# Graph attention over 16 graphs on one core: mask comparison to ScalarE, normalization to GpSimd, the first two graphs' clamps and sums to VectorE

## The chip, the cores and the metric

The kernel runs on one core of a Trainium2 chip. The metric is the device time of one execution in microseconds (us), the median of three runs; less is better. The core has five engines that work side by side and wait for each other by semaphores: TensorE (PE in the rows; its weight loads are PEld), VectorE (DVE), ScalarE (ACT), GpSimd (POOL) and SyncE (SP), whose queue issues most DMAs here.

## What is computed

The program is a chain of four residual layers over 16 graphs of 512 nodes with 128 features. The change is in the first, masked attention; the other three (a mixture of experts, a relational graph layer, a second mixture of experts) keep their code.

```python
x = x + gnn(layernorm(x), adj, ...)     # the layer that the change touches
x = x + ffn(layernorm(x), ...)          # 8 experts, top 2
x = x + relational(layernorm(x), adj, ...)
x = x + ffn2(layernorm(x), ...)         # 8 experts, top 2

# inside gnn
allowed = (adj > 0) | (swapaxes(adj, 1, 2) > 0) | eye
scores  = where(allowed, q @ k.T, -inf)           # 8 heads of 16
ctx     = softmax(scores) @ v
```

## The kernel before

`attend` computes q, k, v and the masked attention. Its unit of work is half a graph's heads (a *unit*, 4 heads; 32 units for 16 graphs). All engines run the same outer loop `for it in range(-5, 32)` with an inner `for kt in range(4)`, each its own part of it, in the order in which the code is written; nothing reorders it. In step `it` TensorE takes the second pass of unit `it` (scores by key, mask added, exponentials on ScalarE, product with v) and, between its pieces, the first pass of unit `it + 2` (scores by query, of which VectorE takes the masked row maxima). A graph `b` is prepared two steps ahead of its units: in step `2b - 5` (`first_of`) its adjacency is turned on TensorE in kt 1 and 2 and its normalized rows are turned in kt 3; in step `2b - 4` (`second_of`) q, k and v are projected, and q and k go to DRAM as a high and a low part, from where SyncE loads them as a unit's operands (`load_unit`, `store_parts`). The first units can therefore start only when graphs 0 and 1 are prepared: in step -3 TensorE turns the rows of graph 1, and right behind that, in step -2, come the first scores of unit 0.

Preparing a graph needs, on GpSimd before the change and in this order: `norm(b)` (from the variance that VectorE computed, eight 128x4 operations, lines 404 to 418, for the factor and the shift of each row), `mask(b)` (line 389 adds the clamped adjacency and its transpose, line 391 turns the sum into 0 or -1e30, line 393 opens the diagonal), `clamp(b + 2)` (line 373, int32 adjacency to bfloat16 between 0 and 5), and `split(b)` (lines 426 to 432, an expert's weights for a later layer, with `load_pack` at 381). Ahead of the loop GpSimd also writes the constants (lines 435 to 445), runs `clamp(0)`, and in graph 0's turn `clamp(1)`. ScalarE copies the transposed adjacency (line 487), writes the normalized rows (`normed`, line 496), copies the turned rows (line 503), writes the high part (line 509) and takes the exponentials (line 468). VectorE takes the variance (lines 566, 569), the low part (line 573), the row maxima (line 554) and `look` (line 589, a running maximum of the adjacency). SyncE's `store_rows(b)` stores the normalized rows, then issues the loads of a later x and of the adjacency of graph b + 2 (line 291). `clamp(b + 2)` writes the buffer that `look(b)` and `mask(b)` read, and waits for both:

```python
pool.wait_ge(adj_in[b % 2], 16 * (b // 2 + 1))
if b >= 2:
    pool.wait_ge(adjT_ps, 2 * b - 2)
    pool.wait_ge(merged, b - 1)
    pool.wait_ge(seen, b - 1)
```

Of the kernel before, what the change touches and what calls it, by code (L numbers as in the profile page):

```python
# [213 lines left out]
def attend(nc, x, adj, wqkv, bqkv, identf, identb, xn_d, qk_d, adjT_d, ctx_d, many, packs):  # L214
# [3 lines left out]
    with ExitStack() as c:  # L218
# [9 lines left out]
        noteye = sb("noteye", [P, P], BF16)  # L228
# [3 lines left out]
        r, s, minus = sb("r", [P, 2, NT], F32), sb("s", [P, NT], F32), sb("minus", [P, 2, NT], F32)  # L232
# [23 lines left out]
        weights_in, scaled, ones, cleared = sem("weights_in"), sem("scaled"), sem("ones"), sem("cleared")  # L256
        x_in, adj_in, adj_cast = many_of("x_in", WAYS), many_of("adj_in", 2), sem("adj_cast")
        ln_own, var_ready, root_own, norm_ready, xn_ready, xn_out = sem("ln_own"), sem("var_ready"), sem("root_own"), sem("norm_ready"), sem("xn_ready"), many_of("xn_out", 2)
        adjT_ps, adjT_sb, adjT_out = sem("adjT_ps"), sem("adjT_sb"), many_of("adjT_out", 2)
        merged, closed, nm_ready, seen = sem("merged"), sem("closed"), sem("nm_ready"), sem("seen")  # L260
# [26 lines left out]
        with nc.Block() as block:  # L287
# [77 lines left out]
            def _(pool):  # L365
# [29 lines left out]
                def norm(b):  # L395

                    h, n = b % 2, 7 * b
                    pool.wait_ge(var_ready, b + 1)
                    if b >= 2:
                        pool.wait_ge(xn_ready, b - 1)  # L400
                    if b >= 1:
                        pool.wait_ge(norm_ready, b)
                    mean, var, inv = mv[:, h, :, 0], mv[:, h, :, 1], r[:, h]
                    nc.gpsimd.tensor_scalar(spread[:], var, EPS, None, ALU.add).then_inc(root_own, 1)
                    pool.wait_ge(root_own, n + 1)
                    nc.gpsimd.tensor_tensor(inv, spread[:], root[:], ALU.pow).then_inc(root_own, 1)
                    pool.wait_ge(root_own, n + 2)
                    nc.gpsimd.tensor_tensor(s[:], inv, inv, ALU.mult).then_inc(root_own, 1)
                    pool.wait_ge(root_own, n + 3)
                    nc.gpsimd.tensor_tensor(s[:], s[:], spread[:], ALU.mult).then_inc(root_own, 1)  # L410
                    pool.wait_ge(root_own, n + 4)
                    nc.gpsimd.tensor_scalar(s[:], s[:], -0.5, 1.5, ALU.mult, ALU.add).then_inc(root_own, 1)
                    pool.wait_ge(root_own, n + 5)
                    nc.gpsimd.tensor_tensor(inv, inv, s[:], ALU.mult).then_inc(root_own, 1)
# [19 lines left out]
                for k in range(AHEAD):  # L434
                    nc.gpsimd.memset(ks[k][:].bitcast(F32), 1.0).then_inc(ones, 1)
                nc.gpsimd.memset(noteye[:], 1.0).then_inc(cleared, 1)
                nc.gpsimd.memset(root[:], -0.5).then_inc(cleared, 1)
                nc.gpsimd.memset(va[:], 0.0).then_inc(cleared, 1)
                nc.gpsimd.memset(kinds[:], 0.0).then_inc(cleared, 1)
                clamp(0)  # L440
                nc.gpsimd.memset(nothing[:], 0.0).then_inc(cleared, 1)
                pool.wait_ge(cleared, 5)
                nc.gpsimd.affine_select(out=noteye[:], in_=noteye[:], compare_op=ALU.not_equal, fill=0.0,
                                        base=0, pattern=[[-1, P]], channel_multiplier=1).then_inc(cleared, 1)
                nc.gpsimd.memset(va[:, :, :, :, HD:HD + 1], 1.0).then_inc(cleared, 1)
                load_pack(0)
                pool.wait_ge(cleared, 7)
# [14 lines left out]
            def _(act):  # L462
# [52 lines left out]
                act.wait_ge(scaled, 3)  # L515
                for it in range(FIRST, UNITS):
# [1639 lines left out]
```

## Time and profile before

| | |
|---|---|
| median of three runs | 1984.96 us (1984.53 to 1987.58) |
| the profiled execution | 1987.07 us, of which 1985.3 us are the span of its instructions |
| busy in the span | PE 70%, PEld 41%, DVE 61%, ACT 49%, POOL 59% |
| attention layer | from the start to about 652 us of the span |

The times in the rows count from the start of the span. The profiled execution is one of its own, 1.8 us longer than its span and 0.1% longer than the median. The busy shares are means over five stages with different limits; what the change is worth has to be read from the attention layer, and there from its start and its steady part apart.

### The profile page before, as it was taken

Reading aid. Unit: us, or ns where it says so; the run is one execution under the profiler, and the core shown is the slowest. Engines: PE = TensorE matmul, PEld = TensorE weight load, DVE = VectorE, ACT = ScalarE, POOL = GpSimd, SP = SyncE. Lnnn points to the kernel's source line nnn. Section 1 sums busy time; section 2 is a strip of 40 time slices with the busy share of each in tenths; the row PEclk is TensorE's granted clock in tenths of the full one; section 3 lists DMA queues with packets and bytes.
Section 4 is the critical chain, followed back from the end, with each engine's and each line's share of the span. In section 5 each row is a group of like instructions: output and inputs, shape, how many; then the busy total and the mean of one; then the engine's idle time right before and its main releaser. Section 6 shows DMA issues by size and latency. Waiting matters only on the chain. (4 is left out here: it accounts for less than half of the span.)

```text
span 1985.3 us, 30666 instructions
## 1 busy us (share of the span) xinstructions
PE 1388.1 (70%) x7629; PEld 823.0 (41%) x7629; DVE 1215.6 (61%) x4477; ACT 970.9 (49%) x1877; POOL 1163.9 (59%) x1035
## 2 busy tenths in 40 slices
PE   1599989999999377667714877526575509999940
PEld 1234334334334244444413555414343407777730
DVE  1567667676674147676653776445766516777747
ACT  1166667666666235333403655324444307887730
POOL 9887787888840325565643777712655633666640
PEclk9599999999999588787857999766666759999975
DMA  5566667767641412321224665352541145666639
GB/s 164 150 196 187 183 182 196 222 202 207 192 142 38 130 56 84 99 91 47 62 95 139 205 199 183 113 167 77 158 139 60 62 146 198 228 237 234 225 105 292
DMA packets 214192, 302.41 MB, mean 152 GB/s; under 512 B 23984, under 2 KB 132528, under 8 KB 209072
## 3 DMA queue, kind: packets, MB, share of 16 engines
q1 hardware_dynamic: 190000, 244.55, 40.5%
q0 software_dynamic: 24064, 56.47, 8.6%
q8 instruction: 42, 0.69, 0.1%
q14 instruction: 86, 0.70, 0.1%
HBM read 186.52 MB, written 114.15 MB: 151 GB/s over the span
## 5 line engine op out<-in xcount | busy, mean ns | idle before, releaser
L1470 POOL DMA_INDIRECT y_d<-e_ys,e_goal x312 | 328.6, 1053 | 208.7 <-DVE e_ys L1538 124.7
L554 DVE CUSTOM_DVE_ANT_0 a_junk<-a_s,a_nm 128x512 bf16<-128x512 f32 x512 | 329.3, 686 | 193.2 <-PE a_s L632 189.0
L468 ACT ACTIVATE a_pt<-a_s 128x512 f32<-128x512 f32 x512 | 279.3, 603 | 158.9 <-PE a_s L653 156.8
L632 PE MATMUL a_s<-a_ks,a_qs 48*128 48x512 f32 x512 | 190.9, 567 | 50.0 <-DVE a_parts L573 27.0
L1577 ACT ACTIVATE e_h_high<-e_ps_h,e_pack 128x512 fp32r<-128x512 f32 x234 | 163.6, 699 | 87.6 <-PE e_ps_h L1614 87.6
L1522 DVE TENSOR_TENSOR e_h_low<-e_h_full,e_h_high 128x512 fp32r<-128x512 f32 x234 | 162.7, 696 | 71.3 <-ACT e_h_full L1578 71.2
L810 POOL DMA_INDIRECT xs_d<-f_xo,f_rslot_i x128 | 123.5, 965 | 80.9 <-DVE f_rslot_i L914 40.9
L1578 ACT ACTIVATE e_h_full<-e_ps_h,e_pack 128x512 f32<-128x512 f32 x234 | 164.1, 701 | 0.0
L810 POOL DMA_INDIRECT xs_d<-g_xo,g_rslot_i x128 | 123.6, 966 | 48.5 <-issue 44.6
L642 PE MATMUL a_s<-a_qs,a_ks 49*128 49x512 f32 x512 | 150.5, 541 | 0.0
L653 PE MATMUL a_s<-a_nm,identb 64*128 64x512 bf16 x512 | 129.9, 391 | 0.5
L391 POOL TENSOR_SCALAR a_nm<-a_nm 128x2048 bf16<-128x2048 bf16 x16 | 126.4, 7899 | 1.4
L663 PE MATMUL a_ps_c<-a_pt,a_va 128*32 128x512 f32 x1024 | 123.5, 598 | 0.0
L632 PEld LDWEIGHTS a_s<-a_ks,a_qs 48*128 48x128 f32 x512 | 74.3, 199 | 101.0 <-DVE a_mx L554 40.3
L373 POOL TENSOR_SCALAR a_adj_b<-a_adj_i 128x2048 bf16<-128x2048 int32 x16 | 113.4, 7090 | 3.8 <-DMA a_adj_i<-adj 2.6
L1583 ACT ACTIVATE e_yT<-e_ps_y,e_pack 128x512 f32<-128x512 f32 x78 | 53.9, 691 | 116.8 <-PE e_ps_y L1614 116.8
L1606 PE MATMUL e_ps_x<-identf,e_xs 128*128 128x128 f32 x312 | 49.3, 282 | 87.4 <-DMA e_xs<-xs_d 87.4
L647 PE MATMUL a_s<-a_nm,identb 64*128 64x512 bf16 x512 | 110.2, 392 | 0.0
L1612 PE MATMUL e_ps_h<-e_xT,e_pack 128*128 128x512 f32 x234 | 102.0, 436 | 9.6 <-DVE e_xT L1517 5.0
L1823 POOL TENSOR_TENSOR g_part<-g_rest,g_part 128x128 bf16<-128x128 f32 x64 | 31.1, 490 | 118.6 <-ACT g_part L1861 117.1
L1612 PE MATMUL e_ps_y<-e_h_high,e_pack 128*128 128x512 f32 x234 | 99.8, 426 | 0.0
L389 POOL TENSOR_TENSOR a_nm<-a_adj_b,a_adjT 128x2048 bf16<-128x2048 bf16 x16 | 65.2, 4076 | 57.6 <-issue 51.1
(301 smaller groups left out, 3284.6 us busy)
## 6 DMA issues: line engine op xcount, KB each, us to landing
e_pack<-split_d SPq DMA_DIRECT2D x39, 1026.5 KB, 5.4
qk_d<-a_parts SPq DMA_DIRECT2D x96, 256.0 KB, 3.1
e_xs<-xs_d SPq DMA_DIRECT2D x78, 260.0 KB, 4.7
e_pack<-split_d SPq DMA_DIRECT2D x39, 513.5 KB, 3.8
a_adj_i<-adj SPq DMA_DIRECT2D x16, 1024.0 KB
a_qs<-qk_d SPq DMA_DIRECT2D x64, 192.0 KB, 5.9
a_ks<-qk_d SPq DMA_DIRECT2D x64, 192.0 KB, 6.5
adjT_d<-a_adjT SPq DMA_DIRECT2D x16, 512.0 KB, 10.2
```

What stands on the lines that cost most here:

```text
L391: nc.gpsimd.tensor_scalar(mask_of(b), mask_of(b), 0.0, NEG, ALU.is_le, ALU.mult).then_inc(closed, 1)
L468: nc.scalar.activation(pt[:, m], s2[hh][:], ACT.Exp).then_inc(exp_done, 1)
L554: nc.vector.tensor_tensor_reduce(out=junk[:, n % 4], in0=s1[bank["scores", u, j]][:], in1=mask_of(u // GROUPS)[:, qt], scale=1.0, scalar=- ...
L632: nc.tensor.matmul(take(at)[:], strip(qs[k], hh, SCORE, slice(qt * P, (qt + 1) * P)), strip(ks[k], hh, SCORE, slice(0, N)), start=True, st ...
L642: nc.tensor.matmul(s2[hh][:], strip(ks[k], hh, SCORE + 1, slice(kt * P, (kt + 1) * P)), strip(qs[k], hh, SCORE + 1, slice(0, N)), start=Tr ...
L653: nc.tensor.matmul(s2[hh][:], identb[other], mask_of(u // GROUPS)[other, kt], start=False, stop=True).then_inc(s2_ps, 1)
L810: self.nc.gpsimd.indirect_dma_start(self.xs_d, bass.IndirectOffsetOnAxis(self.slot_i[:, h, k, t:t + 1], 0), rows[:, t], None).then_inc(sel ...
L1470: g.indirect_dma_start(y_d, bass.IndirectOffsetOnAxis(goal[:, h, t:t + 1], 0), ys[:, h, t], None).then_inc(y_out[h], 16)
L1522: v.tensor_tensor(h_low[:, h, f], h_full[:, h, f], h_high[:, h, f].bitcast(F32), ALU.subtract).then_inc(low_sb, 1)
L1577: nc.scalar.activation(h_high[:, h, f], ps_h[n % 4][:], func, bias=bias)
L1578: nc.scalar.activation(h_full[:, h, f], ps_h[n % 4][:], func, bias=bias).then_inc(h_sb, 1)
L1612: nc.tensor.matmul(out, high, rows[0], start=start, stop=False)
```

## The change

The work of three operations changes engine, and the constants of the start with them. The order on TensorE stays as it was.

- **Comparison.** Line 391 goes. The diagonal is now added (identity added to the sum) instead of multiplied, and `closed(b)` on ScalarE makes the mask in one ACTIVATE over 128x2048: relu(1e30 - 1e30 * sum), that is 1e30 where nothing connects and 0 elsewhere. The maximum on VectorE subtracts it, and TensorE adds it through a negated identity (`eye_less`). `closed(b)` stands in step `2b - 4`, behind the exponentials of kt 3.
- **Normalization.** `normed` on ScalarE goes. `norm(b)` on GpSimd writes the normalized rows itself, with two 128x512 operations (subtract the mean, multiply by the factor); the two 128x4 operations for the shift go.
- **First two graphs.** `clamp(0)`, `clamp(1)`, `mask(0)` and `mask(1)` run on VectorE, as do the memsets of `va`, `kinds` and the `ks` buffers, and the variance of graph 0 is taken ahead of VectorE's loop.

```diff
@@ GpSimd: mask and norm
-                    nc.gpsimd.tensor_scalar(mask_of(b), mask_of(b), 0.0, NEG, ALU.is_le, ALU.mult).then_inc(closed, 1)
-                    pool.wait_ge(closed, b + 1)
-                    nc.gpsimd.tensor_tensor(diagonal_of(b), diagonal_of(b), wide(noteye[:], [P, NT, P]), ALU.mult).then_inc(nm_ready, 1)
+                    nc.gpsimd.tensor_tensor(diagonal_of(b), diagonal_of(b), wide(identb[:], [P, NT, P]), ALU.add).then_inc(opened, 1)
...
+                    nc.gpsimd.tensor_tensor(xn[:, h], x_raw[:, b % WAYS], mean.broadcast_to(each), ALU.subtract).then_inc(root_own, 1)
...
-                    nc.gpsimd.tensor_tensor(minus[:, h], mean, inv, ALU.mult).then_inc(root_own, 1)
-                    pool.wait_ge(root_own, n + 7)
-                    nc.gpsimd.tensor_scalar(minus[:, h], minus[:, h], -1.0, None, ALU.mult).then_inc(norm_ready, 1)
+                    nc.gpsimd.tensor_tensor(xn[:, h], xn[:, h], r[:].rearrange("p (t o) -> p t o", o=1).broadcast_to(each), ALU.mult).then_inc(xn_ready, 1)
@@ GpSimd: the loop
                 for b in range(B):
-                    norm(b)
-                    if b == 0:
-                        clamp(1)
-                    mask(b)
+                    if b > 0:
+                        norm(b)
+                    if b >= 2:
+                        mask(b)
@@ ScalarE
-                def normed(b):
...
-                        ins = nc.scalar.activation(xn[:, h, t], x_raw[:, b % WAYS, t], ACT.Identity, bias=minus[:, h, t:t + 1], scale=r[:, h, t:t + 1])
+                def closed(b):
+
+                    act.wait_ge(opened, b + 1)
+                    at = mask_of(b).rearrange("p t n -> p (t n)")
+                    nc.scalar.activation(at, at, ACT.Relu, bias=far[:], scale=NEG).then_inc(nm_ready, 1)
@@ VectorE ahead of its loop
+                for k in range(2):
+                    nc.vector.memset(ks[k][:].bitcast(F32), 1.0).then_inc(ones, 1)
+                norm(0)
+                clamp(0)
+                nc.vector.memset(va[:], 0.0).then_inc(cleared, 1)
...
+                clamp(1)
+                for k in range(2, AHEAD):
+                    nc.vector.memset(ks[k][:].bitcast(F32), 1.0).then_inc(ones, 1)
...
+                        if kt == 2 and first_of(it) in (0, 1):
+                            mask(first_of(it))
```

How the instructions stand on an engine, before and now. On GpSimd, from the end of `norm(0)` to the split of the first weights, before (L416 and L418 end `norm(0)`, the first L373 is `clamp(1)`, the next three rows are `mask(0)`, the second L373 is `clamp(2)`):

```order
L416 TENSOR_TENSOR a_minus<-a_mv,a_r 128x4
L418 TENSOR_SCALAR a_minus<-a_minus 128x4
L373 TENSOR_SCALAR a_adj_b<-a_adj_i 128x2048
L389 TENSOR_TENSOR a_nm<-a_adj_b,a_adjT 128x2048
L391 TENSOR_SCALAR a_nm<-a_nm 128x2048
L393 TENSOR_TENSOR a_nm<-a_nm,a_noteye 128x4x128
L373 TENSOR_SCALAR a_adj_b<-a_adj_i 128x2048
L381 DMA a_w_raw<-pack 128x515
L426 TENSOR_TENSOR a_w_high<-a_w_raw,a_nothing 128x512
```

and now the same stretch on GpSimd, with the line numbers of the changed kernel (L374 is `clamp(2)`, L405 begins `norm(1)`):

```order
L416 TENSOR_TENSOR a_r<-a_r,a_s 128x4
L418 TENSOR_TENSOR a_xn<-a_xn,a_r 128x512
L382 DMA a_w_raw<-pack 128x515
L442 MEMSET a_nothing 128x1024
L374 TENSOR_SCALAR a_adj_b<-a_adj_i 128x2048
L382 DMA a_w_raw<-pack 128x515
L426 TENSOR_TENSOR a_w_high<-a_w_raw,a_nothing 128x512
L428 TENSOR_TENSOR a_w_low<-a_w_raw,a_w_high 128x512
L430 DMA split_d<-a_w_high 128x512
L431 DMA split_d<-a_w_low 128x512
L432 DMA split_d<-a_w_raw 128x3
L405 TENSOR_SCALAR a_spread<-a_mv 128x4
```

Between the norms of graphs 0 and 1 GpSimd has lost `clamp(1)` and the whole of `mask(0)`; `clamp(2)` and the first split are left.

On VectorE, its first work before (variance, `look(0)`, the two low parts, v):

```order
L566 BN_STATS a_stats<-a_x_raw 128x6 x4
L569 BN_AGGR a_mv<-a_stats 128x2 x4
L589 TENSOR_TENSOR a_kinds<-a_kinds,a_adj_b 128x2048
L573 SCALAR_TENSOR_TENSOR a_parts<-a_s_0,a_bias,a_parts 128x512
L573 SCALAR_TENSOR_TENSOR a_parts<-a_s_1,a_bias,a_parts 128x512
```

and now (L589 is the clamp, L595 and L597 are `mask(0)`, L584 is `look(0)`):

```order
L561 BN_STATS a_stats<-a_x_raw 128x6 x4
L564 BN_AGGR a_mv<-a_stats 128x2 x4
L589 TENSOR_SCALAR a_adj_b<-a_adj_i 128x2048
L603 MEMSET a_va 128x4096
L605 MEMSET a_va 128x128
L606 MEMSET a_kinds 128x1024
L589 TENSOR_SCALAR a_adj_b<-a_adj_i 128x2048
L610 MEMSET a_ks 128x1024 x2
L595 TENSOR_TENSOR a_nm<-a_adj_b,a_adjT 128x2048
L597 TENSOR_TENSOR a_nm<-a_nm,identb 128x4x128
L584 TENSOR_TENSOR a_kinds<-a_kinds,a_adj_b 128x2048
L568 SCALAR_TENSOR_TENSOR a_parts<-a_s_0,a_bias,a_parts 128x512
```

Two clamps, five memsets and `mask(0)` now stand between the variance of graph 0 and its low parts.

On ScalarE, the preparation of graph 0 before:

```order
L487 COPY a_adjT<-a_s_0 128x1024
L487 COPY a_adjT<-a_s_1 128x1024
L496 ACTIVATE a_xn<-a_x_raw,a_minus,a_r 128x128 x4
L503 COPY a_xT<-a_s_2 128x512
L509 ACTIVATE a_parts<-a_s_0,a_bias 128x512
L509 ACTIVATE a_parts<-a_s_1,a_bias 128x512
```

and now:

```order
L483 COPY a_adjT<-a_s_0 128x1024
L483 COPY a_adjT<-a_s_1 128x1024
L495 COPY a_xT<-a_s_2 128x512
L501 ACTIVATE a_parts<-a_s_0,a_bias 128x512
L501 ACTIVATE a_parts<-a_s_1,a_bias 128x512
L489 ACTIVATE a_nm<-a_nm,a_far 128x2048
```

The four small ACTIVATEs are gone from their place ahead of the turned rows, and one large one stands behind the high parts.

## Rows read from the trace of the kernel before

**Rows 1.** Windows of 40 us: length, busy us per engine, TensorE clock, DMA, GB/s.
```profile
40.00:80.00 40.00, 12.93 (x25) 5.00 (x25) 10.23 (x30) 3.61 (x7) 36.12 (x21) 0.51 0.48 137
360.00:400.00 40.00, 36.23 (x255) 15.09 (x254) 26.47 (x81) 25.71 (x49) 34.10 (x19) 1.00 0.67 198
```

**Rows 2.** Waits, 0 to 640 us: total us, times, longest us.
```profile
ACT a_pt L468 <- PE a_s L653: 152.7, 166, 2.3
PE a_s L685 <- ACT a_xn L496: 35.6, 3, 28.4
```

**Rows 3.** Timeline of GpSimd, 0 to 75 us: start, length, then line and tiles.
```profile
6.16 3.51 POOL L438 MEMSET a_va<- 128x4096 f32 x1
21.93 1.02 POOL L404 TENSOR_SCALAR a_spread<-a_mv 128x4 f32<-128x4 f32 x1 [1.06 <-DVE a_mv L569]
25.90 7.09 POOL L373 TENSOR_SCALAR a_adj_b<-a_adj_i 128x2048 bf16<-128x2048 int32 x1
37.21 7.98 POOL L391 TENSOR_SCALAR a_nm<-a_nm 128x2048 bf16<-128x2048 bf16 x1
46.51 7.08 POOL L373 TENSOR_SCALAR a_adj_b<-a_adj_i 128x2048 bf16<-128x2048 int32 x1
58.96 0.23 POOL L404 TENSOR_SCALAR a_spread<-a_mv 128x4 f32<-128x4 f32 x1
61.51 0.20 POOL L416 TENSOR_TENSOR a_minus<-a_mv,a_r 128x4 f32<-128x4 f32 x1
66.15 7.09 POOL L391 TENSOR_SCALAR a_nm<-a_nm 128x2048 bf16<-128x2048 bf16 x1
```

**Rows 4.** Timeline of VectorE, SyncE's queue and ScalarE, 20 to 65 us.
```profile
20.45 0.87 DVE L566 BATCH_NORM_STATS2 a_stats<-a_x_raw 128x6 f32<-128x128 f32 x4 [20.45 <-POOL a_va L445]
21.65 1.20 DVE L589 TENSOR_TENSOR a_kinds<-a_kinds,a_adj_b 128x2048 bf16<-128x2048 bf16 x1
33.88 0.75 DVE L573 SCALAR_TENSOR_TENSOR a_parts<-a_s,a_bias,a_parts 128x512 fp32r<-128x512 f32 x1 [0.96 <-ACT a_parts L509]
36.34 1.87 DVE L589 TENSOR_TENSOR a_kinds<-a_kinds,a_adj_b 128x2048 bf16<-128x2048 bf16 x1
42.54 0.80 SPq L324 DMA_DIRECT2D a_qs<-qk_d  x2
62.08 1.65 ACT L496 ACTIVATE a_xn<-a_x_raw,a_minus,a_r 128x128 f32<-128x128 f32 x4 [25.34 <-POOL a_minus L418]
```

**Rows 5.** First load of x (issue, landing); fourth adjacency: issue, and GpSimd's clamp.
```profile
2.91 0.50 SPq L294 DMA_DIRECT2D a_x_raw<-x  x1
DMA to landing us min/median/max: 5.9/5.9/5.9
64.75 0.55 SPq L291 DMA_DIRECT2D a_adj_i<-adj  x1
76.91 7.09 POOL L373 TENSOR_SCALAR a_adj_b<-a_adj_i 128x2048 bf16<-128x2048 int32 x1 [2.42 <-DMA a_adj_i<-adj]
```

**Rows 6.** Groups by shape: count, busy us, mean ns of one, idle before.
```profile
L426 POOL TENSOR_TENSOR a_w_high<-a_w_raw,a_nothing 128x512 fp32r<-128x512 f32 x8 | 10.3, 1286 | 0.2
L1908 DVE TENSOR_SCALAR g_mask<-g_aT 128x2048 bf16<-128x2048 bf16 x16 | 11.1, 694 | 0.3
L554 DVE CUSTOM_DVE_ANT_0 a_junk<-a_s,a_nm 128x512 bf16<-128x512 f32 x512 | 329.3, 686 | 193.2 <-PE a_s L632 189.0 <-DVE a_mx L554 0.2
```

**Rows 7.** Page, DMA issues: count, KB each, median us to landing.
```profile
a_ks<-qk_d SPq DMA_DIRECT2D x64, 192.0 KB, 6.5
```

**Rows 8.** Timeline of ScalarE, TensorE and GpSimd in the steady part, 329 to 347 us.
```profile
329.72 1.09 ACT L468 ACTIVATE a_pt<-a_s 128x512 f32<-128x512 f32 x2 [0.97 <-PE a_s L653]
335.92 0.51 PE L642 MATMUL a_s<-a_qs,a_ks 49*128 49x512 f32 x2
336.44 0.23 POOL L404 TENSOR_SCALAR a_spread<-a_mv 128x4 f32<-128x4 f32 x1 [0.27 <-DVE a_mv L569]
346.55 0.63 PE L685 MATMUL a_s<-identf,a_xn 128*128 128x128 f32 x4
```

More of the change, by code:

```diff
@@ L432, in split @@
                     nc.gpsimd.dma_start(out[:, 2 * wide_:2 * wide_ + hc + 1], raw[:, wide_:wide_ + hc + 1]).then_inc(w_gone, 16)
[L434 to L445, printed above, removed]
+                nc.gpsimd.memset(root[:], -0.5).then_inc(pool_consts, 1)
+                nc.gpsimd.memset(eye_less[:], 0.0).then_inc(pool_consts, 1)
+                nc.gpsimd.memset(far[:], -NEG).then_inc(pool_consts, 1)
+                pool.wait_ge(pool_consts, 3)
+                nc.gpsimd.affine_select(out=eye_less[:], in_=eye_less[:], compare_op=ALU.not_equal, fill=-1.0,
+                                        base=0, pattern=[[-1, P]], channel_multiplier=1).then_inc(pool_consts, 1)
+                norm(0)
                 load_pack(0)
[L447 removed]
+                nc.gpsimd.memset(nothing[:], 0.0).then_inc(pool_consts, 1)
+                pool.wait_ge(pool_consts, 5)
                 for b in range(B):
[L449 to L452 removed]
+                    if b > 0:
+                        norm(b)
+                    if b >= 2:
+                        mask(b)
                     if b + 2 < B:
@@ L534, in _ @@
                                 turned_x(b, ps)
-                            if kt == 2:
-                                normed(b)
-                        elif second_of(it) is not None and kt < 3:
-                            high(second_of(it), kt - 1, s1[bank["work", it, kt]])
+                        elif second_of(it) is not None:
+                            b = second_of(it)
+                            if kt < 3:
+                                high(b, kt - 1, s1[bank["work", it, kt]])
+                            else:
+                                closed(b)
                 result(UNITS - 1)
@@ L589, in look, with clamp, mask @@
                     nc.vector.tensor_tensor(kinds[:], kinds[:], adj_b[:, b % 2].rearrange("p t m -> p (t m)"), ALU.max).then_inc(seen, 1)
+                def clamp(b):
+                    dve.wait_ge(adj_in[b % 2], 16)
+                    nc.vector.tensor_scalar(adj_b[:, b % 2], adj_i[:, b % 2], 0.0, 5.0, ALU.max, ALU.min).then_inc(adj_cast, 1)
+                def mask(b):
+                    dve.wait_ge(adj_cast, b + 1)
+                    dve.wait_ge(adjT_sb, 2 * b + 2)
+                    nc.vector.tensor_tensor(mask_of(b), adj_b[:, b % 2], adjT[:, b % 2], ALU.add).then_inc(merged, 1)
+                    dve.wait_ge(merged, b + 1)
+                    nc.vector.tensor_tensor(diagonal_of(b), diagonal_of(b), wide(identb[:], [P, NT, P]), ALU.add).then_inc(opened, 1)
+                for k in range(2):
+                    nc.vector.memset(ks[k][:].bitcast(F32), 1.0).then_inc(ones, 1)
+                norm(0)
+                clamp(0)
+                nc.vector.memset(va[:], 0.0).then_inc(cleared, 1)
+                dve.wait_ge(cleared, 1)
+                nc.vector.memset(va[:, :, :, :, HD:HD + 1], 1.0).then_inc(cleared, 1)
+                nc.vector.memset(kinds[:], 0.0).then_inc(cleared, 1)
+                dve.wait_ge(cleared, 3)
+                clamp(1)
+                for k in range(2, AHEAD):
+                    nc.vector.memset(ks[k][:].bitcast(F32), 1.0).then_inc(ones, 1)
                 dve.wait_ge(weights_in, 48)
                 dve.wait_ge(scaled, 3)
-                dve.wait_ge(cleared, 7)
                 for it in range(FIRST, UNITS):
```

54 lines of the change are left out of this document (26 added, 28 removed).

## The prediction

> **What bounds the kernel now.** I read the windows of 40 us first. Between 40 and 80 us TensorE is busy for 12.9 of 40 us and GpSimd for 36.1; between 360 and 400 us TensorE has 36.2 and GpSimd 34.1 [rows 1]. So the attention layer has a start in which GpSimd is the full engine, and a long steady part in which TensorE is. The waits say the same: ScalarE's exponentials wait 166 times for TensorE, never over 2.3 us, while TensorE waits only 3 times for the normalized rows, but once for 28.4 us [rows 2]. A regular stall would stand there 16 times; this is a stall of the start.
>
> The timeline of GpSimd shows whose turn it was. Graph 0's norm begins at 21.93 us, because the variance on VectorE was held until 20.45 by GpSimd's own constants and its first clamp [rows 3, 4]. Then come `clamp(1)` at 25.90, the three operations of `mask(0)`, and `clamp(2)` at 46.51; then, from 53.6 to 58.96 us, the first split; only then `norm(1)` [rows 3]. ScalarE, idle for 25.3 us, writes the rows of graph 1 from 62.08 to 63.73 us [rows 4], TensorE turns them, and the first scores follow. Unit 0's operands were not what it waited for: their load was issued at 42.54 [rows 4] and such a load lands in 6.5 us [rows 6, 7], near 50 us. So 63.7 us is the time to compare: whatever brings the rows of graph 1 forward brings the rest forward, until something else is last.
>
> **The change, step by step.** *The new chain to the rows of graph 1.* x of graph 0 lands at 2.91 + 5.9 = 8.8 us [rows 5]. The variance takes 21.65 - 20.45 = 1.2 us [rows 4], so it is known at 10.0 us.
>
> On VectorE there follow, ahead of anything that others need from it, `clamp(0)`, memsets, `clamp(1)`, `mask(0)`, `look(0)`. The trace has no clamp from int32 on VectorE. Its nearest rows are the same operation on 16-bit data, 0.69 us, and an operation at 0.686 us for 512 columns, four of which make 2.7 us [rows 6]; I take 1.4, since the operation is the same and only the input is twice as wide. It has no VectorE memset either: GpSimd writes 4096 columns in 3.5 us [rows 3], VectorE at 0.686 per 512 would need 5.5 [rows 6]; I take 4.4 for that one, in the middle, and by the same proportion 1.3 for the two small ones and 2.3 for the two of 1024. `mask(0)` is a sum of 128x2048 at 1.2 us (21.65) to 1.87 (36.34) [rows 4] and a quarter of that for the diagonal, 1.7 together; `look(0)` is 1.2. Sum: 1.4 + 4.4 + 1.3 + 1.4 + 2.3 + 1.7 + 1.2 = 13.7, so VectorE has looked at 23.7 us. With all low ends it is 20.4, with all high ends 29.6.
>
> The Trainium skill (VectorE: DVE Perf Modes, sections on zero memsets and on the perf-mode tier table) gives a memset one cycle per element and tensor_scalar on 4-byte data 1.23 us for 2048 elements; its 693 ns for 16-bit data is the trace's 694. By it, as an estimate, the sum would be 13.0 in place of 13.7, which would change nothing, since the adjacency below lands later than that.
>
> GpSimd's `norm(b)` becomes longer: from 58.96 to 62.08 it was 3.1 us, of which the last two operations (from 61.51) took 0.57 and go [rows 3, 4]; two operations of 128x512 come, at 1.29 us like the split's [rows 6] and 0.08 of gap: 3.1 - 0.6 + 2.7 = 5.3 us. That they read a broadcast operand is in no row of this shape; from below they are worth 1.29, from above I allow twice that, since it is one more stream to step. The first call costs 0.8 more (1.02 against 0.23 us) [rows 3]. So the rows of graph 0 are there at 10.0 + 6.1 = 16.1 us. SyncE stores them, loads an x, and issues the adjacency of graph 2 one microsecond later (63.73 to 64.75 before) [rows 4, 5], at 17.1. The same load took 64.75 to 76.9 = 12.1 us in the busy stretch [rows 5]; the quieter first x took 5.9. Here the queues are nearly empty: 7, so 24.1 us.
>
> `clamp(2)` needs both that load and `look(0)`: it starts at 24.2 us. It takes 7.1 us [rows 3]. VectorE's `mask(1)` and `look(1)` fall into it, and such pairs show in the trace: GpSimd's comparison took 7.98 us beside VectorE's `look` of 1.87, and 7.09 us without [rows 3, 4]. I add one such 0.9 (bounds 0 and 2.9, the full length of those operations): 32.2. Behind it stand a load and a split, 53.59 to 58.96 = 5.4 us [rows 3]: 37.6. `norm(1)` adds 5.3: the rows of graph 1 are there at **42.9 us, against 63.7: 20.8 us** earlier.
>
> *What could be last instead.* VectorE's two low parts of graph 0 now stand behind that queue: 23.7 + 1.5 = 25.2 us. From the end of the second one (34.63) to the issue of unit 0's load (42.54) it took 7.9 us [rows 4], so 33.1 us, plus four issues (1.7) and 6.5 to land [rows 4, 7]: 41.3. That is 1.6 us under the 42.9: the cover is thin, but the 7.9 held a contest with the adjacency of graph 2, which now is over by then. `closed(0)` on ScalarE follows `mask(0)` at about 23 us and takes some 2 us; the first maximum needs it behind the rows of graph 1.
>
> *From there on* the order on TensorE is that of before, at the same halved clock (0.51 in the window [rows 1]), since TensorE is idle ahead of it in either kernel. `norm(2)` waited for VectorE and for the split in front of it, which start from a load that moves with the rest. So 20.8 us is carried through.
>
> *The steady part.* GpSimd loses 7.9 us of comparison per graph and gains 2.2: it was not the bound, so this is worth nothing there. ScalarE loses four small ACTIVATEs (1.65 us [rows 4]) and gains one over 2048 columns. A pair of exponentials, 1024 columns, is 1.09 us [rows 8], so 2.2 us. It stands behind the exponentials of kt 3, which end at 330.81; it ends at 333.0, the next pair runs until 334.1, and TensorE comes for those banks at 335.92 [rows 8]: hidden with 1.8 us to spare, by TensorE's products with v in kt 0. The normalized rows are done 5.3 us after GpSimd's start at 336.44, at 341.7, and TensorE takes them at 346.55 [rows 8]: 4.8 us to spare. The subtraction in the maximum, the negated identity and the wait of VectorE's variance on the rows of two graphs earlier cost nothing that a row would show.
>
> **Sum.** 1985.3 - 20.8 = 1964.5 us of span, 1987.07 - 20.8 = 1966.3 us for the profiled execution. That one lies 0.1% over the median shown, so the median is 1984.96 - 20.8 = **1964.2 us**.
>
> **The rivals.** *VectorE holds GpSimd up.* `clamp(0)` starts at the moment in which `norm(0)` does, and `mask(1)` and `look(1)` run beside `clamp(2)`. If each delays GpSimd for its full length, 1.4 us come on the rows of graph 0 (and so on the adjacency's load) and 2.0 more on `clamp(2)`: 17.4 us of gain, 1967.6. For it speaks the pair 7.98 and 7.09; against it that GpSimd lost 0.9 to an operation of 1.87. The Trainium skill (SBUF — State Buffer, Who interferes with whom) has VectorE instructions with two SBUF inputs, and those in a 2-port mode, shut GpSimd out for the whole instruction; the trace agrees that they disturb each other, not that it is in full.
>
> *The start is held by slow ends.* If the adjacency takes 12 us again, or VectorE's queue has its high ends and the broadcast operations their double price, `clamp(2)` starts at 29.4 and the gain is 11 to 15 us: 1970 to 1974.
>
> *Slower: the comparison is not hidden on ScalarE.* Fourteen graphs are prepared under running exponentials. If none of the 2.2 us had cover, they would cost 31 us and the time would be 1995. It decides from 20.8 / 14 = 1.5 us per graph beyond the 1.8 of cover, that is from an ACTIVATE of about 5.5 us, or from a sum that GpSimd delivers so late. Against it: 34.1 of 40 us on GpSimd become less, and the sum is ready a whole step before ScalarE asks.
>
> *No gain.* Unit 0's operands or another load of the start land no sooner than at 60 us: about 1983. It would take twice the time of every load above.
>
> *More gain.* ScalarE's 1.65 us leave kt 2, where the next exponentials follow at once. If half a microsecond per graph of that reached TensorE, 7 us more: 1957. Against it: TensorE's transposes at 346.55 show no idle time ahead of them [rows 8].
>
> **How the numbers follow.** A difference of 0.2%, 4 us, is about what a measurement of this kernel can tell from none. I give the forecast (1961.5 to 1966.5) 0.62, VectorE holding GpSimd up 0.16, slow ends 0.10, more gain 0.05, no gain 0.03, slower 0.04. The first three and a little of the fifth lie within 1960 to 1973: with the low ends of every term the chain gives 40.8 and 1962.1, and the spread of the runs shown (0.15%) is added there. Faster: 0.62 + 0.16 + 0.10 + 0.05 = 0.93; same 0.03; slower 0.04.
>
> **What the profile will show.** If right: `clamp(2)` on GpSimd starts near 24 us, the multiply of graph 1's rows ends near 43, the first exponentials some 21 us earlier, and from there the same distances as before; the large ACTIVATE on ScalarE near 2.2 us, and no new wait of TensorE for it. Wrong would be: a `look(0)` that ends past 27 us, an adjacency landing past 27, a wait of VectorE's maxima on unit 0's load, or a steady step of TensorE that has grown.

## The result and the profile after

| kernel | median us (range, runs) | ratio to before (95% interval) |
|---|---|---|
| before | 1984.74 (1976.87 to 1987.58, 4) | |
| changed | 1960.53 (1957.54 to 1963.35, 4) | 0.9868 (0.984 to 0.9897) |

The ratio is a gain of 26.2 us (20.4 to 31.8) on 1984.96, or 1958.8 us; 20.8 and 1964.2 were forecast, and 1960 was the low end of the range. The profiled execution took 1963.35 us, its span 1961.6. The windows that answer to [rows 1], in the same columns:

```profile
40.00:80.00 40.00, 30.48 (x85) 14.19 (x85) 27.98 (x81) 7.81 (x10) 24.10 (x23) 0.50 0.71 207
360.00:400.00 40.00, 36.34 (x253) 16.05 (x256) 29.25 (x88) 26.92 (x49) 28.23 (x19) 1.00 0.73 220
```

TensorE does 30.5 us of work in the first window, where it did 12.9. In the steady window it does what it did, and GpSimd has 5.9 us less to do. The waits between 0 and 640 us (total, times, longest), which answer to [rows 2]:

```profile
ACT a_pt L464 <- PE a_s L674: 152.1, 166, 2.3
POOL a_adj_b L374 <- DMA a_adj_i<-adj: 39.3, 9, 11.4
PE a_s L706 <- POOL a_xn L418: 19.5, 2, 17.0
```

The exponentials wait as often and as long as before. The long wait of TensorE for normalized rows shrank from 28.4 to 17.0 us. New is how long GpSimd's clamp waits for its load: 39.3 us in nine waits. In the kernel before it was 2.6 us in two, one of which stands in [rows 5]:

```profile
POOL a_adj_b L373 <- DMA a_adj_i<-adj: 2.6, 2, 2.4
```

The timeline of the start, 2 to 50 us, has the whole chain:

```profile
10.12 1.19 DVE L589 TENSOR_SCALAR a_adj_b<-a_adj_i 128x2048 bf16<-128x2048 int32 x1
...
12.11 3.47 DVE L603 MEMSET a_va<- 128x4096 f32 x1 [0.80 <-issue]
...
14.76 1.04 POOL L418 TENSOR_TENSOR a_xn<-a_xn,a_r 128x512 f32<-128x512 f32 x1
...
16.81 0.56 SPq L292 DMA_DIRECT2D a_adj_i<-adj  x1
17.01 1.60 DVE L589 TENSOR_SCALAR a_adj_b<-a_adj_i 128x2048 bf16<-128x2048 int32 x1
...
22.21 1.22 DVE L584 TENSOR_TENSOR a_kinds<-a_kinds,a_adj_b 128x2048 bf16<-128x2048 bf16 x1
...
23.34 1.40 DVE L568 SCALAR_TENSOR_TENSOR a_parts<-a_s,a_bias,a_parts 128x512 fp32r<-128x512 f32 x2
25.38 7.10 POOL L374 TENSOR_SCALAR a_adj_b<-a_adj_i 128x2048 bf16<-128x2048 int32 x1 [7.86 <-DMA a_adj_i<-adj]
26.90 4.08 DVE L595 TENSOR_TENSOR a_nm<-a_adj_b,a_adjT 128x2048 bf16<-128x2048 bf16 x1 [0.37 <-ACT a_adjT L483]
30.35 0.80 SPq L325 DMA_DIRECT2D a_qs<-qk_d  x2
...
37.80 0.23 POOL L405 TENSOR_SCALAR a_spread<-a_mv 128x4 f32<-128x4 f32 x1
41.37 1.04 POOL L418 TENSOR_TENSOR a_xn<-a_xn,a_r 128x512 f32<-128x512 f32 x1
42.47 1.12 PE L706 MATMUL a_s<-identf,a_xn 128*128 128x128 f32 x4 [16.97 <-POOL a_xn L418]
```

The reader follows GpSimd: rows of graph 0 done at 15.8, a wait of 7.86 us that ends with the adjacency's landing at 25.4, `clamp(2)` and the split, `norm(1)` from 37.8, and the rows of graph 1 at 42.41. TensorE takes them at 42.47, against 63.78. From there the lead is carried: the first product of the second pass starts at 75.49 instead of 97.11, and the layer's last copy on ScalarE ends at 629.89 instead of 651.56. The rows for it, before:

```profile
63.78 1.12 PE L685 MATMUL a_s<-identf,a_xn 128*128 128x128 f32 x4 [28.39 <-ACT a_xn L496]
97.11 0.80 PE L642 MATMUL a_s<-a_qs,a_ks 49*128 49x512 f32 x2
650.97 0.59 ACT L474 COPY a_ctx<-a_ps_c 128x512 f32<-128x512 f32 x1 [1.14 <-PE a_ps_c L663]
```

and now:

```profile
75.49 0.80 PE L663 MATMUL a_s<-a_qs,a_ks 49*128 49x512 f32 x2
629.30 0.58 ACT L470 COPY a_ctx<-a_ps_c 128x512 f32<-128x512 f32 x1 [1.14 <-PE a_ps_c L684]
```

In the steady part a step of TensorE takes 16.4 or 19.2 us by turns in both traces. The timeline there, 309 to 326 us, answers to [rows 8]:

```profile
309.10 2.00 ACT L489 ACTIVATE a_nm<-a_nm,a_far 128x2048 bf16<-128x2048 bf16 x1
...
311.00 1.08 ACT L464 ACTIVATE a_pt<-a_s 128x512 f32<-128x512 f32 x2
...
314.87 0.23 POOL L405 TENSOR_SCALAR a_spread<-a_mv 128x4 f32<-128x4 f32 x1 [5.18 <-DVE a_mv L564]
...
318.45 1.04 POOL L418 TENSOR_TENSOR a_xn<-a_xn,a_r 128x512 f32<-128x512 f32 x1
...
324.97 0.63 PE L706 MATMUL a_s<-identf,a_xn 128*128 128x128 f32 x4
```

The large ACTIVATE takes 2.00 us between two pairs of exponentials. The normalized rows are done 5.5 us before TensorE takes them.

### The profile page after: what moved, and what is told of

Same layout as the page of the kernel before. It is cut to its first block and busy times, and to the rows that moved or that the text cites. A ratio compares the mean times of both kernels' runs of the same rounds, so it can differ in the third digit from the quotient of the medians.

```text
span 1961.6 us, 30592 instructions
## 1 busy us (share of the span) xinstructions
PE 1382.7 (70%) x7617; PEld 820.5 (42%) x7629; DVE 1232.6 (63%) x4490; ACT 974.7 (50%) x1829; POOL 1042.8 (53%) x1007
## 5 line engine op out<-in xcount | busy, mean ns | idle before, releaser
L674 PE MATMUL a_s<-a_nm,a_eye_less 64*128 64x512 bf16 x512 | 130.1, 390 | 0.5
L374 POOL TENSOR_SCALAR a_adj_b<-a_adj_i 128x2048 bf16<-128x2048 int32 x14 | 99.2, 7084 | 39.7 <-DMA a_adj_i<-adj 39.3
L668 PE MATMUL a_s<-a_nm,a_eye_less 64*128 64x512 bf16 x512 | 110.5, 392 | 0.0
L1634 PE MATMUL e_ps_h<-e_xT,e_pack 128*128 128x512 f32 x234 | 102.0, 436 | 8.2 <-DVE e_xT L1539 4.1
L1634 PE MATMUL e_ps_y<-e_h_high,e_pack 128*128 128x512 f32 x234 | 99.9, 427 | 0.7 <-DVE e_h_low L1544 0.7
L1635 PE MATMUL e_ps_h<-e_xT,e_pack 128*128 128x512 f32 x234 | 94.3, 403 | 0.0
L1636 PE MATMUL e_ps_h<-e_xT,e_pack 128*128 128x512 f32 x234 | 94.3, 403 | 0.0
L1636 PE MATMUL e_ps_y<-e_h_high,e_pack 128*128 128x512 f32 x234 | 93.3, 399 | 0.0
```

The source lines that it names most:

```text
L674: nc.tensor.matmul(s2[hh][:], eye_less[other], mask_of(u // GROUPS)[other, kt], start=False, stop=True).then_inc(s2_ps, 1)
L1634: nc.tensor.matmul(out, high, rows[0], start=start, stop=False)
L1636: return nc.tensor.matmul(out, low, rows[0], start=False, stop=stop)
```

## The experiments

Theory A: only the start of the layer counts; the moves of the comparison and of the normalization are worth nothing in the steady part. Rival B: some of the gain lies elsewhere, in the steady part or in the four later stages. The table gives, for each kernel, the ratio and, from its trace, when TensorE turns the rows of graph 1, when the first product of the second pass starts, and when ScalarE's last copy of the layer ends, here called the layer's end (us).

| kernel | ratio (95%) | rows of graph 1 | first product | layer's end |
|---|---|---|---|---|
| before | | 63.78 | 97.11 | 651.56 |
| changed | 0.9868 (0.984 to 0.9897) | 42.47 | 75.49 | 629.89 |
| before_again | 1.0006 (0.999 to 1.0021) | 63.77 | 97.12 | 650.13 |
| after_again | 0.9866 (0.9843 to 0.9889) | 43.42 | 76.46 | 630.90 |
| cmp_back | 0.9871 (0.9851 to 0.9892) | 41.83 | 74.86 | 627.75 |
| norm_back | 0.9859 (0.9836 to 0.9881) | 41.46 | 74.79 | 630.23 |
| relu_twice | 0.9868 (0.9845 to 0.9891) | 41.55 | 74.57 | 630.43 |
| delayed | 0.9991 (0.9975 to 1.0007) | 62.71 | 95.73 | 651.20 |
| first_back | 0.9948 (0.9928 to 0.9968) | 53.69 | 86.72 | 641.47 |
| norm1_first | 0.984 (0.9817 to 0.9863) | 32.87 | 68.18 | 621.05 |
| norm1_low_first | 0.9862 (0.9841 to 0.9883) | 32.87 | 68.18 | 624.02 |
| after_fourth | 0.9885 (0.9867 to 0.9904) | 41.70 | 74.73 | 630.21 |

**Both kernels again.** No edit.

> The kernel before, unchanged, against itself. Theory A (the change is worth only the start of the attention layer, 21.7 us by the two traces; what the medians show beyond that is spread of the untouched layers): ratio 1.000, its interval at least 0.002 wide, attention layer ends within 0.3 us of 651.6 us, and the layers behind it take another length than the 1330.2 us of the first profile by 1 us or more. Theory B (the untouched layers have a fixed length that the change also shortened by 2 us): the layers behind take 1330 us within 0.5.

> The changed kernel once more, with more rounds. Theory A: ratio to before near 0.989 (1 - 21.7/1985), attention layer ends within 0.3 us of 629.9, layers behind anywhere from 1326 to 1333 us. Theory B: ratio near 0.987 and layers behind at 1328 us again, within 0.5.

The second copy of before gives 1.0006, the second of the changed kernel 0.9866. That is nearer to the 0.987 of Theory B than to the 0.989 of A, while the stages behind the layer took 1325.7 and 1324.3 us, where B had fixed them at 1330 and 1328: neither theory is borne out whole. The layer's ends scatter by up to 3 us within one kernel, so every expectation that bound it to tenths was too tight. What scatters is step 0 of TensorE, 18.2 to 21.3 us in these traces: the granted clock goes from 0.5 to 1.0 between 2.5 and 11.1 us after the first product, in either kernel. Where it rises within 3.2 us step 0 takes 18.2 to 18.5 us, at 8.1 to 8.8 us it takes 19.9 to 20.1, and at 10.1 to 11.1 us 20.9 to 21.3.

Behind step 0 nothing is left to explain within the layer. From the start of step 1 to the start of step 28 TensorE takes 477.05 to 477.29 us in the five traces of the kernel before (117.00 to 594.05 in the first), 476.74 to 476.87 in the five of the changed kernel (95.50 to 572.35), and 476.69 to 477.35 in those of all kernels below.

**Comparison back on GpSimd** (`cmp_back`, for graphs 2 to 15):

```diff
                     nc.gpsimd.tensor_tensor(diagonal_of(b), ..., ALU.add).then_inc(opened, 1)
+                    pool.wait_ge(opened, b + 1)
+                    nc.gpsimd.tensor_scalar(mask_of(b), mask_of(b), 0.0, -NEG, ALU.is_le, ALU.mult).then_inc(nm_ready, 1)
...
-                            else:
+                            elif b < 2:
                                 closed(b)
```

> The changed kernel with the comparison of graphs 2 to 15 back on GpSimd (one operation of 128x2048 behind the diagonal), graphs 0 and 1 as changed. Theory A: in the steady part neither GpSimd nor ScalarE is the bound, so the attention layer ends at 629.9 us within 0.3 and the ratio is that of the changed kernel. Rival C (the comparison's move pays in the steady part, GpSimd being at 34 of 40 us): the layer ends later by 14 graphs times 0.3 us or more, 634 us or later.

Its group by shape in the layer (count, busy us, mean ns, idle before):

```profile
L394 POOL TENSOR_SCALAR a_nm<-a_nm 128x2048 bf16<-128x2048 bf16 x14 | 99.3, 7093 | 1.2
```

GpSimd works 99.3 us more, and the time does not change: 0.9871 beside 0.9866. The layer ends at 627.75, 6 us ahead of Rival C's 634, of which a step 0 of 18.5 us gives 1.5.

**Normalization back on ScalarE** (`norm_back`; `norm` as before the change, and):

```diff
+                def normed(b):
...
+                        ins = nc.scalar.activation(xn[:, h, t], x_raw[:, b % WAYS, t], ACT.Identity, bias=minus[:, h, t:t + 1], scale=r[:, h, t:t + 1])
...
+                            if kt == 2:
+                                normed(b)
```

> The changed kernel with the normalization as before: GpSimd makes factor and shift, ScalarE writes the rows. Theory A (the move of the normalization is worth nothing, neither at the start nor in the steady part): rows of graph 1 within 0.6 us of 42.5, attention layer ends within 1.7 us of 629.9, ratio that of the changed kernel within 0.001. Rival H (it takes 1.65 us per graph off ScalarE's path): attention ends 4 us or more later.

```profile
L497 ACT ACTIVATE a_xn<-a_x_raw,a_minus,a_r 128x128 f32<-128x128 f32 x64 | 26.5, 496 | 13.6 <-POOL a_minus L417 13.6
```

Again nothing: 0.9859, the rows of graph 1 are as early, and the layer ends at 630.23, where Rival H had it near 634 or later. ScalarE's 1.65 us in kt 2 cost TensorE nothing, which rules out the rival of more gain by that road.

**Twice the work on ScalarE** (`relu_twice`): two ACTIVATEs of 1024 columns into a spare tile ahead of the large one.

```diff
+                    for k in range(2):
...
+                        nc.scalar.activation(spare[:], at[:, 2 * N * k:2 * N * (k + 1)], ACT.Relu, bias=far[:], scale=NEG).then_inc(spare_done, 1)
```

> The changed kernel with the comparison on ScalarE done twice, the first time into a spare tile that nothing reads. Theory A (hidden, 1.8 us of cover per graph): 2.1 us more per graph use up the cover and a few tenths, so the attention layer ends 0 to 7 us later, 630 to 637. Rival G (no cover): 14 graphs times 2.1 us, 659 us, ratio 1.003.

ScalarE in its timeline, 303 to 316 us:

```profile
309.49 2.33 ACT L493 ACTIVATE a_spare<-a_nm,a_far 128x1024 bf16<-128x1024 bf16 x2
311.85 2.00 ACT L495 ACTIVATE a_nm<-a_nm,a_far 128x2048 bf16<-128x2048 bf16 x1
313.76 2.04 ACT L465 ACTIVATE a_pt<-a_s 128x512 f32<-128x512 f32 x4
```

4.4 us instead of 2.0 stand between the exponentials and are still hidden: the four late ones run without a gap, the steps stay at 16.4 and 19.2 us. The layer ends at 630.43, far from Rival G's 659. The cover is larger than the 4.0 us that the prediction gave it (2.2 and 1.8 to spare).

**The start delayed** (`delayed`): 21 memsets on GpSimd ahead of `norm(1)`, nothing else.

```diff
                 for b in range(B):
+                    if b == 1:
+                        for k in range(21):
+                            nc.gpsimd.memset(nothing[:], 0.0).then_inc(pool_consts, 1)
+                            pool.wait_ge(pool_consts, 6 + k)
```

> The changed kernel, with 21 memsets of 1 us each on GpSimd ahead of the norm of graph 1, so that its rows come when they came before (63.8 us); all else as changed. Theory A (only the start counts): the attention layer ends within 1.7 us of 651 us, and the ratio to before is 1.000. Rival E (the change saves some 4 us more, somewhere behind the start, since the ratio 0.9866 is 26 us and the attention layer shows 20 to 22): ratio 0.998, and the layers behind attention are shorter than the kernel before's by 2 us or more again.

Its timeline on GpSimd and TensorE:

```profile
36.80 21.14 POOL L447 MEMSET a_nothing<- 128x1024 f32 x21
...
62.71 1.11 PE L710 MATMUL a_s<-identf,a_xn 128*128 128x128 f32 x4 [36.84 <-POOL a_xn L418]
```

With every moved operation in its new place and only the rows of graph 1 held back to 62.71 us, nearly all of the gain is gone: 0.9991 leaves 1.8 us (-1.4 to 5.0), and the first product is still 1.4 us earlier than before. With the equal steps above this is the main evidence for A. It does not exclude Rival E: its 0.998 lies in the interval too, and the stages behind the layer took 1325.9 us, 4 us less than in the first trace of before, but no less than the 1325.7 of `before_again`.

**First two graphs back on GpSimd** (`first_back`): clamps and sums of graphs 0 and 1 in GpSimd's old order; constants, Relu and normalization stay moved.

```diff
+                clamp(0)
                 norm(0)
...
-                    if b >= 2:
-                        mask(b)
+                    if b == 0:
+                        clamp(1)
+                    mask(b)
...
-                clamp(0)
...
-                clamp(1)
...
-                        if kt == 2 and first_of(it) in (0, 1):
-                            mask(first_of(it))
```

> The changed kernel with the clamps and sums of graphs 0 and 1 back on GpSimd; comparison on ScalarE, normalization on GpSimd, constants on VectorE as changed. Theory A: GpSimd's chain is clamp of graph 0 (to 15.2 us), norm (20.8), load and memset (22.6), clamp of graph 1 (29.7), sum and diagonal (35.1), clamp of graph 2 (42.2), split (47.6), norm of graph 1: its rows near 52.2 us, 9.7 later than changed; attention ends near 639.5, ratio near 0.992. Rival F (the move of the comparison alone gives the gain): rows of graph 1 within 3 us of 42.5, ratio 0.988 or less.

```profile
8.16 7.09 POOL L374 TENSOR_SCALAR a_adj_b<-a_adj_i 128x2048 bf16<-128x2048 int32 x1 [5.05 <-DMA a_adj_i<-adj]
...
23.07 7.09 POOL L374 TENSOR_SCALAR a_adj_b<-a_adj_i 128x2048 bf16<-128x2048 int32 x1
...
30.24 5.08 POOL L390 TENSOR_TENSOR a_nm<-a_adj_b,a_adjT 128x2048 bf16<-128x2048 bf16 x1
...
36.64 7.07 POOL L374 TENSOR_SCALAR a_adj_b<-a_adj_i 128x2048 bf16<-128x2048 int32 x1
...
53.69 1.12 PE L704 MATMUL a_s<-identf,a_xn 128*128 128x128 f32 x4 [21.58 <-POOL a_xn L418]
```

About half of the lead is left in the trace (10.1 of 21.3 us), and 10.3 us (6.4 to 14.3) in the ratio. Rival F is out; the rows come 1.5 us later than A had them, since `clamp(1)` starts 0.5 us later and the sum takes 5.08 us. The rows split the lead. `clamp(1)` starts at 23.07 instead of 25.90 [rows 3], 2.8 us net for the constants that GpSimd no longer writes, less its longer `norm(0)`. From there to TensorE it is 30.6 us instead of 37.9, 7.3 us net for the comparison that `mask(0)` no longer holds. The other 11.2 are the clamps and sums: `clamp(2)` starts at 25.38 in the changed kernel and at 36.64 here. So the comparison's move is worth 7 us of the start as long as `mask(0)` is on GpSimd, and nothing for the graphs behind.

**A better start** (`norm1_first`): `norm(1)` ahead of `clamp(2)` and the first split.

```diff
                 pool.wait_ge(pool_consts, 5)
+                norm(1)
                 for b in range(B):
-                    if b > 0:
+                    if b > 1:
                         norm(b)
```

> The changed kernel with the norm of graph 1 ahead of the clamp of graph 2 on GpSimd. Theory A (the chain adjacency of graph 2, clamp, split, norm of graph 1 is what the start waits for): the rows of graph 1 are ready near 31 us instead of 42.4, unit 0's operands (landed at 36.2 us) are last, first scores near 37 instead of 43.5, the attention layer ends near 623.5 us and the ratio is near 0.986. Rival D (the start is held by transfers as well: the next adjacency and the stores, issued 11 us earlier, delay unit 0's load): first scores at 40 us or later, gain over the changed kernel 3.5 us or less.

Timeline of VectorE, GpSimd, SyncE's queue and TensorE:

```profile
24.06 3.20 SPq L312 DMA_DIRECT2D qk_d<-a_parts  x6
...
26.85 1.23 DVE L596 TENSOR_TENSOR a_nm<-a_adj_b,a_adjT 128x2048 bf16<-128x2048 bf16 x1 [0.37 <-ACT a_adjT L484]
26.97 2.02 POOL L407 TENSOR_TENSOR a_r<-a_spread,a_root 128x4 f32<-128x4 f32 x1
...
30.15 0.80 SPq L325 DMA_DIRECT2D a_qs<-qk_d  x2
...
32.87 1.12 PE L707 MATMUL a_s<-identf,a_xn 128*128 128x128 f32 x4 [7.43 <-POOL a_xn L418]
...
36.19 1.22 PE L654 MATMUL a_s<-a_ks,a_qs 48*128 48x512 f32 x3 [2.20 <-DMA a_ks<-qk_d]
```

The rows are 9.6 us earlier than in the changed kernel, the first product 7.3: now the first scores wait for unit 0's operands, the step that the prediction had as next in line. They start at 36.19, so Rival D (40 us or later) is out. The layer's end is 8.8 us earlier in these traces, of which 1.5 are a shorter step 0 and thus luck. The median is 1956.13 beside 1962.46 for the changed kernel in the same comparison. It is the best start found, though the two intervals still overlap.

**Its low parts earlier** (`norm1_low_first`): on top of `norm1_first`, `clamp(1)` and `look(0)` behind the two low parts on VectorE.

```diff
-                clamp(1)
...
+                            if kt == 3 and second_of(it) == 0:
+                                clamp(1)
+                                look(0)
...
-                        if kt == 3 and first_of(it) is not None:
+                        if kt == 3 and first_of(it) is not None and first_of(it) > 0:
                             look(first_of(it))
```

> norm(1) on GpSimd stands ahead of clamp(2) and the first split, as in norm1_first, and on VectorE clamp(1) and look(0) move behind the two low parts of graph 0. Theory (in norm1_first the first scores waited for unit 0's operands, which wait for the low parts): the low parts end near 22.5 us in place of 24.8, unit 0's operands land some 1.8 us earlier, and the attention layer ends 1 to 2 us ahead of norm1_first's 621.05 us, near 619.5; ratio to the kernel before 0.982 to 0.984. Rival (something else is last, such as the mask of graph 0 or the adjacency's landing): the layer ends within 1 us of 621 and the ratio stays at 0.984.

Timeline, then the window of 24 to 28 us in `norm1_first` and in this kernel (the last but one column is the DMA share):

```profile
21.45 3.53 SPq L312 DMA_DIRECT2D qk_d<-a_parts  x6
...
22.17 0.75 DVE L569 SCALAR_TENSOR_TENSOR a_parts<-a_s,a_bias,a_parts 128x512 fp32r<-128x512 f32 x1 [0.75 <-ACT a_parts L502]
...
30.08 0.80 SPq L325 DMA_DIRECT2D a_qs<-qk_d  x2
...
36.20 1.22 PE L656 MATMUL a_s<-a_ks,a_qs 48*128 48x512 f32 x3 [2.21 <-DMA a_ks<-qk_d]
```

```profile
24.00:28.00 4.00, 1.21 (x16) 0.93 (x16) 3.60 (x12) 2.20 (x3) 1.27 (x2) 0.84 0.97 374
24.00:28.00 4.00, 1.07 (x16) 0.90 (x16) 3.96 (x12) 1.95 (x3) 0.85 (x1) 0.89 1.04 406
```

The rival is right in its mechanism. The low parts end 1.8 us earlier and their stores are issued 2.6 us earlier (21.45 against 24.06), yet unit 0's load starts at 30.08 instead of 30.15. SyncE waits 5.0 us for the landing of the stores where it waited 2.8. In this start the transfers set unit 0, not VectorE. The DMA engines are full, and the adjacency of graph 2 (issued at 16.80) and the transposed adjacency were issued ahead of the stores; that these two hold them up is likely, but no run held one of them back. The layer ends 3.0 us later than in `norm1_first`, outside the 1 us that the rival allowed; 2.4 of it are the clock again (step 0 of 20.95 against 18.51).

**26 us or 21?** Five kernels with the same start gave ratios worth 26 to 28 us, and the layer in the traces 20 to 24. More traces of both kernels, no edit:

> The kernel before, unchanged, for a further trace. Theory (the difference of 26 us in untraced times against 21 in the traces is spread between executions): its traced time lies anywhere from 1980 to 1990 us, and the mean of the traced times of the kernel before comes near 1986. Rival (the trace itself takes away part of the difference): its traced time lies near 1981 to 1983 again, some 4 us under the untraced median of the kernel before.

> As the third trace of the kernel before: by spread the four traced times lie on both sides of 1986 us; by the rival they lie below it, all but the first. In either case the attention layer ends at 650 to 652 us.

> The changed kernel for a third trace. Either theory: attention layer ends at 629 to 632 us. By spread alone its traced time lies on either side of the untraced 1961; by the rival (the trace takes away part of the difference) it lies above it, near 1963.

Traced times: 1986.78 and 1990.66 us for before, 1964.65 for the changed kernel. With the earlier ones the mean of before is 1986.4 (four traces, 1981.13 to 1990.66), so for this kernel the trace takes nothing away. The four traces of the changed kernel (1960.45 to 1965.96) have a mean of 1963.6, 2.9 us above that of its eleven untraced executions. That is the direction that the rival forecast, within the scatter, and it stays open.

Last, the layer alone, and the changed kernel on the same chip. The edit in both: the calls of the four later stages go, and one block copies x to the output.

```diff
-        after_attention(...); experts(...); relations(...); experts(...); finish(...)
+                sp.dma_start(out, x).then_inc(made, 16)
```

> The kernel before with the attention layer alone: the later stages are left out, and a copy of x is stored as the output. Theory (only the start counts, the rest is scatter of the later stages): the layer and a short copy behind it, some 650 us to the layer's end plus 20 to 30 us for the copy of 4 MB, in all 670 to 685, with a scatter of under 3 us between executions. Rival (part of the difference arises in the layer when no trace is taken): its untraced times lie 3 to 5 us above what its trace shows.

> The changed kernel with the attention layer alone: the later stages are left out, and a copy of x is stored as the output. Theory: 20 to 22 us under the kernel before cut in the same way, in untraced times as in the traces. Rival: 24 to 27 us under it, as the whole kernels differ.

> The changed kernel, whole, beside the two that are cut. By the theory (scatter of the later stages, another on each chip) the ratio to the kernel before is between 0.986 and 0.9905, 19 to 28 us; by the rival it is again 0.986 to 0.988.

The first line of their pages, before and changed:

```profile
span 671.0 us, 11482 instructions
```

```profile
span 646.3 us, 11419 instructions
```

The layer alone takes 672.05 to 673.00 us before (five runs, median 672.44) and 648.05 to 650.89 after (median 649.00): 23.3 us between the means, 21.2 between the nearest runs and 25.0 between the farthest. The untraced times do not lie above the traced one (672.66 before), which speaks against the rival of `before_layer`. The whole kernel there gave 0.9885, 22.8 us. So 21 to 25 us of the gain lie in the layer. The later stages, from their first instruction to the end of the span, took 1321 to 1336 us in the traces; their mean is 1330.1 in four traces of before and 1327.8 in four of the changed kernel, a difference that their scatter hides. The 23.3 lies between the two expectations. Of the 24.7 us between the two spans, 22.0 are the start (97.07 against 75.06), 1.6 a shorter step 0 (18.48 against 20.11), in which the clock rose earlier; scatter of that size is in both kernels. The mean clock (last but two) in the 20 us from about the first product, before and changed:

```profile
97.00:117.00 20.00, 18.30 (x94) 7.54 (x93) 13.95 (x34) 10.47 (x20) 19.66 (x6) 0.78 0.69 195
75.00:95.00 20.00, 18.04 (x106) 7.74 (x105) 14.86 (x38) 11.96 (x21) 15.86 (x9) 0.92 0.67 205
```

Why two of three comparisons of the whole kernels gave 26 us stays open; their intervals reach down to 20 and 22.

## Why the prediction was right in its mechanism and low in its size

**What bounds.** Right: a stall of the start, not of the steady part. `delayed` and the equal steps 1 to 27 show it. None of the four signs of being wrong came: `look(0)` ended at 23.4, the adjacency landed by 25.4, the first scores came right behind the rows of graph 1 (43.51), and the steps stayed at 16.4 and 19.2 us.

**The chain, term by term** (predicted, measured in the changed kernel's trace):

| term | predicted | measured |
|---|---|---|
| variance of graph 0 known | 10.0 | 10.1 |
| VectorE has looked at graph 0 | 23.7 | 23.4 |
| rows of graph 0 | 16.1 | 15.8 |
| adjacency of graph 2, issue to clamp | 17.1 to 24.1 | 16.8 to 25.4 |
| contest on `clamp(2)` | 0.9 | 0 |
| load and split | 5.4 | 5.3 |
| `norm(1)` | 5.3 | 4.6 |
| rows of graph 1 | 42.9 | 42.4 |
| unit 0's operands landed | 41.3 | 36.2 |

Three terms were mis-sized and partly cancel, so that the sum came within 0.5 us is in part luck. The adjacency took 8.6 us to land instead of 7 and is last, as forecast, but by 2.0 us over `look(0)` instead of 0.4. The contest went the other way: GpSimd's `clamp(2)` kept its 7.1 us and VectorE's sum paid, 4.08 us against the 1.23 of `norm1_first`, where GpSimd runs no clamp beside it; nobody waited for that sum. And GpSimd's 128x512 operations with a broadcast operand take 1.04 us instead of 1.29.

**Contest.** So the rival in which VectorE holds GpSimd up did not come true, but its mechanism exists. The prediction held against it that GpSimd lost only 0.9 us to a `look` of 1.87. That look ran from 36.34 to 38.21 and the comparison started at 37.21 [rows 3, 4]: they overlapped for 1.0 us, and nearly all of it was lost. In the changed kernel the clamp started 1.5 us ahead of the sum. In `norm1_first` VectorE's sum started first, at 26.85, and GpSimd's operation at 26.97 took 2.02 us instead of 1.05. The Trainium skill (SBUF — State Buffer, Who interferes with whom) has the one that issues first hold the shared ports for the whole instruction. The trace agrees on who waits, but not on how long: in the changed kernel the sum ended at 30.98, ahead of the clamp's end at 32.48.

**Unit 0's operands.** Right that they are not last, with 6 us of room instead of 1.6, since the load is issued 5.6 us after the low parts instead of 7.9, and lands in 5.8.

**Steady part.** Right in all three edits: worth nothing, by `cmp_back`, `norm_back` and `relu_twice`. The estimate of 2.2 us for the ACTIVATE was 2.00. So the rival of a comparison that isn't hidden falls, and at 4.4 us it would still be hidden. The rival of more gain had 1957, the nearest of all to the 1958.8, but its road, ScalarE's 1.65 us in kt 2, is worth nothing by `norm_back`.

**The step that failed** is the size that was carried through, and the low end set around it. "So 20.8 us is carried through" took the start of one trace and let nothing come behind it. In the traces the rows of graph 1 come 21.3 us earlier (63.73 against 42.41), the first product 21.7 us in the mean of five traces of each kernel (97.10 against 75.41), and the layer alone is 23.3 us shorter. So the chain's own terms miss 0.5 us; what else the whole kernels show, 26.2 us (20.4 to 31.8) at first and 22.8 at last, is in no term of the chain. The scatter of step 0 and of the later stages is wide enough for it; that it is nothing else is not shown.

The low end of 1960 added "the spread of the runs shown (0.15%)" to 1962.1. That spread is 3 us, taken from three runs; by it the low end would have been 1959.2, and not 1960. The executions of the kernel before in all comparisons run from 1977 to 1995 us, and the ratio's own interval is 11 us wide; half of that under 1962.1 is about 1956.

**Memset.** VectorE's memset of 4096 columns took 3.47 us and those of 1024 columns 0.91, or 0.85 and 0.89 ns per column, less than the 4.4 us assumed for the first. The Trainium skill (VectorE: DVE Perf Modes, section on zero memsets) has one cycle per element. The trace agrees that the time grows about with the columns. VectorE's queue took 13.3 us in all (10.1 to 23.4), between the 13.7 forecast and the 13.0 estimated by that page.

## What to carry to other kernels

A long wait that stands once in a view of waits is a stall of the start: add up the chain of operations ahead of it, move what the first item doesn't need, and expect just that once; the same move made for all graphs is worth nothing where the engine is not the bound. When the chain is shortened, ask which transfer was hidden by it: here the adjacency's landing became last at once, and one more step of the same kind ran into full DMA queues. Take the scatter for a range from more than three runs.

## What the runs showed of the hardware that was not expected

- VectorE clamps 128x2048 from int32 to bfloat16 in 1.19 to 1.23 us where GpSimd takes 7.10. It took 1.57 to 1.61 us in the nine traces in which a memset on GpSimd, started 0.4 to 0.5 us earlier, ran beside it (16.56 to 17.52 in the changed kernel, the clamp from 17.01), and 1.22 and 1.23 for the same clamp in `norm1_low_first` and `norm_back`, where none did.
- GpSimd's sum on the diagonal (128x512, bfloat16) takes 2.02 us in the steady part of the changed kernel and 1.15 in the start of `first_back`; in the steady part VectorE's `look` runs beside it and has started first (325.96 against 326.37).
- The granted clock goes from 0.5 to 1.0 from 2.5 to 11.1 us after TensorE's first product of the second pass. In the five traces of the kernel before, whose order of work is the same, it is 2.8 to 10.3 us, and step 0 takes 18.2 to 20.9.
